# Chains of four adding DMAs for the scan's outputs, scans one step later beside the feed-forward, and low weight parts by DMA

## The edit

Three things. The `hc` of steps of the same parity are added in chains: in each 8 steps two chains of four, so TensorE transposes 10 sums instead of 17, with 22 adding DMAs instead of 15; the ring `hc` grows from 4 to 6 buffers. Unit k goes with scan step k - 2, and VectorE's order in a step is scan, scan, product, product instead of scan, product, scan, product; the output of sequence 0 is finished after the last `hid`. From chunk 7 on, ScalarE writes the negated rounded weight as well, and GpSimd starts a DMA that adds the weight onto it, instead of subtracting by an instruction.

```diff
-PAIRS = S // 2 - 1
-HS = 4
-SKIP = (4, N + 4)
+LEAD = 2
+CHAIN = 8
+LINKS = [s for s in range(S - 2) if s % CHAIN > 1]
+ENDS = [s for s in range(S - 2) if s % CHAIN >= CHAIN - 2 or s >= S - 4]
+HS = 6
+SKIP = (1, N + 1)
+
+def low_ins(m):
+    return sum(i % WS == m % WS for i in range(WS, m + 1))
+
+def links_upto(s):
+    return sum(i <= s and i % 2 == s % 2 for i in LINKS)
...
 # GpSimd: low_w
-                pool.tensor_tensor(wg_l[:, s, 0:n], w_r[:, s, 0:n], wg_h[:, s, 0:n].bitcast(F32), ALU.subtract)\
-                    .then_inc(wl_ready, 1)
+                if m < WS:
+                    pool.tensor_tensor(wg_l[:, s, 0:n], w_r[:, s, 0:n], wg_h[:, s, 0:n].bitcast(F32), ALU.subtract)\
+                        .then_inc(wl_ready, 1)
+                else:
+                    pool.dma_start(wg_l[:, s, 0:n].bitcast(F32), w_r[:, s, 0:n], accum_op=ALU.add)\
+                        .then_inc(wl_in[m % WS], 16)
...
-            def add_pair(p):
...
+            def add_link(s):
+                pool.wait_ge(hc_ready, KC * (s + 1))
+                if links_upto(s) > 1:
+                    pool.wait_ge(summed[s % 2], 16 * (links_upto(s) - 1))
+                if s - 2 in SKIP:
+                    pool.wait_ge(skip_in, 16 * (SKIP.index(s - 2) + 1))
+                pool.dma_start(hc[:, s % HS, :, :], hc[:, (s - 2) % HS, :, :], accum_op=ALU.add)\
+                    .then_inc(summed[s % 2], 16)
...
 # GpSimd: the loop over k
-                if k < S:
-                    drive(k)
+                if k >= LEAD:
+                    drive(k - LEAD + 1)
...
-                if k % 2 == 0 and k // 2 <= PAIRS:
-                    add_pair(k // 2 - 1)
+                if k - LEAD in LINKS:
+                    add_link(k - LEAD)
                 hidden(k)
...
 # ScalarE: high_w
+                if m >= WS:
+                    act.activation(wg_l[:, s, 0:n], w_r[:, s, 0:n], ACT.Copy, scale=-1.0)
                 act.activation(wg_h[:, s, 0:n], w_r[:, s, 0:n], ACT.Copy).then_inc(wh_ready, 1)
...
 # ScalarE: the loop over k (tanh first, then both decays, weights one unit earlier)
+                tanh(k)
...
+                if LEAD <= k < NF - 1:
+                    decay(k - LEAD + 1, 0)
...
+                if LEAD <= k < NF - 1:
+                    decay(k - LEAD + 1, 1)
                 for m in range(WS, CHUNKS):
-                    if first_k(m) - 2 == k:
+                    if first_k(m) - 3 == k:
                         high_w(m)
...
 # VectorE: the loop over k
-                s = k - 1
-                if s < S:
+                if k >= LEAD:
                     for kc in range(KC):
-                        scan(s, kc)
-                        weigh_h(s, kc)
-                        if k == 5:
-                            low_x(1, kc)
-                else:
-                    finish(0)
+                        scan(k - LEAD, kc)
+                    for kc in range(KC):
+                        weigh_h(k - LEAD, kc)
+                if k == 5:
+                    for kc in range(KC):
+                        low_x(1, kc)
                 weigh_up(k)
                 silu(k)
...
             hidden_last(NF - 1)
+            finish(0)
             finish(1)
...
 # TensorE: the loop over k
-                if k % 2 == 0 and k // 2 - 2 < PAIRS:
-                    turn_pair(k // 2 - 2)
-                if 2 * PAIRS <= k - 1 < S:
-                    turn_y(k - 1)
+                if k - 2 - LEAD in ENDS:
+                    turn_chain(k - 2 - LEAD)
+                if S - 2 <= k - LEAD < S:
+                    turn_y(k - LEAD)
```

More of the change, by code:

```diff
@@ L181, in build @@
         wl_ready = sem("wl_ready")
+        wl_in = sems("wl_in", WS)
         u_done = sem("u_done")
@@ L196, in build @@
         summed = sems("summed", 2)
-        pair_done = sem("pair_done")
+        chain_done = sem("chain_done")
         skip_ready = sem("skip_ready")
@@ L255, in load_w @@
                 if m >= WS:
-                    sp.wait_ge(wl_ready, m - WS + 1)
+                    if m - WS < WS:
+                        sp.wait_ge(wl_ready, m - WS + 1)
+                    else:
+                        sp.wait_ge(wl_in[m % WS], 16 * low_ins(m - WS))
                     sp.wait_ge(down_done, last_k(m - WS) + 1)
@@ L295, in _ @@
             sp.dma_start(A[:, :], alog).then_inc(alog_in, 16)
+            sp.dma_start(dsk[:, :], dskip).then_inc(dsk_in, 16)
             for m in range(1, 4):
@@ L307, in _ @@
                 load_w(m)
-            sp.dma_start(dsk[:, :], dskip).then_inc(dsk_in, 16)
             for k in range(1, NF):
-                s = k - 1
-                if s + 3 < S:
+                s = k - LEAD
+                if 0 <= s < S - 3:
                     load_b(s + 3)
@@ L407, in _ @@
                         low_w(m)
-                if k == 9:
+                if k == 10:
                     add_delta()
-                if k == 11:
+                if k == 13:
                     make_u()
-                if k - 1 in SKIP:
-                    add_skip(SKIP.index(k - 1))
-                if k % 2 == 0 and k // 2 <= PAIRS:
-                    add_pair(k // 2 - 1)
+                if k - LEAD in SKIP:
+                    add_skip(SKIP.index(k - LEAD))
+                if k - LEAD in LINKS:
+                    add_link(k - LEAD)
                 hidden(k)
@@ L554, in _ @@
             high_w(3)
-            normalise(TB, TB + 2)
             for k in range(1, NF):
-                if k < S:
-                    decay(k, 0)
+                tanh(k)
+                if k == 1:
+                    normalise(TB, NT)
+                if LEAD <= k < NF - 1:
+                    decay(k - LEAD + 1, 0)
                 if k == 7:
                     gates(1)
+                    take_z(0)
+                if LEAD <= k < NF - 1:
+                    decay(k - LEAD + 1, 1)
                 for m in range(WS, CHUNKS):
-                    if first_k(m) - 2 == k:
+                    if first_k(m) - 3 == k:
                         high_w(m)
-                tanh(k)
-                if k == 1:
-                    normalise(TB + 2, NT)
+                if k < 4:
+                    high_w(k + 3)
+                if k in SKIP:
+                    skip(SKIP.index(k))
                 if k == 4:
                     turned_x(1)
[L569 to L577, removed]
                     high_x(1)
@@ L586, in _ @@
                     soft_exp_both()
+                if k == 9:
                     soft_log_both()
@@ L689, in weigh_h @@
                     dve.wait_ge(c_in[s % 3], 16 * (s // 3 + 1))
-                    if s >= HS:
-                        dve.wait_ge(pair_done, s // 2 - 1)
+                    if s - HS in ENDS:
+                        dve.wait_ge(chain_done, ENDS.index(s - HS) + 1)
+                    elif s >= HS:
+                        dve.wait_ge(summed[s % 2], 16 * links_upto(s - HS + 2))
                 dve.tensor_tensor(hc[:, s % HS, kc, :], ps[:, DA + kc, :], cc[:, s % 3, :], ALU.mult)\
@@ L721, in finish @@
             def finish(b):
-                dve.wait_ge(pair_done, N // 2 if b == 0 else PAIRS)
+                dve.wait_ge(chain_done, sum(s < N * (b + 1) for s in ENDS))
                 if b:
@@ L833, in up @@
                 pe.wait_ge(xl_ready, KC * (b + 1))
-                pe.wait_ge(wl_ready, m + 1)
+                if m < WS:
+                    pe.wait_ge(wl_ready, m + 1)
+                else:
+                    pe.wait_ge(wl_in[m % WS], 16 * low_ins(m))
                 if k in (2, 3):
@@ L881, in turn, with turn_chain @@
                 return last
-            def turn_pair(p):
-                pe.wait_ge(summed[p % 2], 16 * (p // 2 + 1))
+            def turn_chain(s):
+                pe.wait_ge(summed[s % 2], 16 * links_upto(s))
                 for kc in range(KC):
-                    last = turn(2 * p + 1, kc)
-                last.then_inc(pair_done, 1)
+                    last = turn(s, kc)
+                last.then_inc(chain_done, 1)
             def turn_y(s):
@@ L921, in _ @@
             down(3)
-            turn_pair(0)
             for k in range(5, NF):
```

## What the kernel has to compute

```
xn = layernorm(x)
# branch 1: selective scan, D_INNER 256, D_STATE 16
x_dbl = xn @ W_xproj.T                    # 64 + 16 + 16 columns: delta, B, C
delta = softplus(delta @ W_dt.T + b_dt)
h[t] = exp(delta[t] * A) * h[t-1] + delta[t] * B[t] * xn[t]    # for each of the 16 states n
y[t] = sum_n h[t][n] * C[t][n] + D * xn[t]
# branch 2: shared swiglu (704 wide) with a sigmoid gate, and 8 experts (176 wide), top 2
out = x + y + sum_e C[t,e] * swiglu_e(xn) + sigmoid(xn @ Wsg) * swiglu_shared(xn)
```

## Baseline

| what | value |
|---|---|
| time, median of 3 runs | 201.55 us (201.54 to 201.74) |
| profiled execution | 201.49 us, span 199.0 us |
| TensorE busy (PE) | 187.0 us, 94% |
| VectorE busy (DVE) | 180.2 us, 91% |
| GpSimd busy (POOL) | 158.2 us, 80% |
| ScalarE busy (ACT) | 96.5 us, 49% |
| granted TensorE clock | 1.0 over the span |
| GpSimd's DMA queue (q0) | 9.44 MB, 25.4% of 16 engines' span |

### One profiled run, no edit

The page is one execution under the profiler, slowest core; times in us unless marked ns, Lnnn a source line. Parts: engine busy times, 40 slices in busy tenths (PEclk is TensorE's granted clock), DMA queues, the critical chain, the costliest instruction groups (busy, mean ns, idle before and its releaser), DMA issues. The chain is left out here.

```text
span 199.0 us, 2790 instructions
## 1 busy us (share of the span) xinstructions
PE 187.0 (94%) x874; PEld 147.2 (74%) x874; DVE 180.2 (91%) x265; ACT 96.5 (49%) x155; POOL 158.2 (80%) x113
## 2 busy tenths in 40 slices
PE   7689989799999999999999999999799999998983
PEld 2337767576877888787878888888588888886772
DVE  1889999999999979998999999999699999999952
ACT  2499865763446953443435446444243434433110
POOL 1145899999587969999989898996998989996200
PEclk9999999999999999999999999999999999999999
DMA  5924945658763798999794949599838394823033
GB/s 179 344 76 162 392 162 147 170 143 182 192 121 105 128 297 219 297 319 244 192 255 151 250 142 242 154 253 254 165 92 214 112 212 111 201 44 71 3 105 105
DMA packets 17480, 35.86 MB, mean 180 GB/s; under 512 B 2105, under 2 KB 4474, under 8 KB 17466
## 3 DMA queue, kind: packets, MB, share of 16 engines
q1 hardware_dynamic: 14202, 25.73, 40.3%
q0 software_dynamic: 2720, 9.44, 25.4%
q10 hardware_dynamic: 544, 0.52, 0.8%
HBM read 24.80 MB, written 1.18 MB: 131 GB/s over the span
## 5 line engine op out<-in xcount | busy, mean ns | idle before, releaser
L683 DVE TENSOR_TENSOR_SCAN ps<-ps,bx 128x512 f32<-128x512 f32 x64 | 78.2, 1222 | 2.5 <-POOL bx L351 2.5
L351 POOL TENSOR_TENSOR bx<-u,bb 128x1024 f32<-128x1024 f32 x31 | 78.8, 2542 | 0.0
L516 ACT ACTIVATE ps<-delta,A 128x512 f32<-128x512 f32 x64 | 44.3, 692 | 69.0 <-DVE hc L692 67.7
L871 PE MATMUL ps<-w_r,hid 128*128 128x256 f32 (+1 forms) x272 | 64.8, 381 | 3.0 <-POOL hid L365 2.3
L871 PEld LDWEIGHTS ps<-w_r,hid 128*128 128x128 f32 (+1 forms) x272 | 50.9, 189 | 13.6 <-issue 6.0
L827 PE MATMUL ps<-xh,wg_h 128*128 128x512 f32 x132 | 56.7, 429 | 2.1 <-DVE ag L712 0.9
L365 POOL TENSOR_TENSOR hid<-ag,qs 128x512 f32<-128x512 f32 (+1 forms) x33 | 47.7, 1444 | 12.4 <-DVE ag L712 12.0
L827 PE MATMUL ps<-xl,wg_h 128*128 128x512 f32 x132 | 52.1, 395 | 0.0
L827 PE MATMUL ps<-xh,wg_l 128*128 128x512 f32 x132 | 52.1, 395 | 0.0
L692 DVE TENSOR_TENSOR hc<-ps,cc 128x512 f32<-128x512 f32 x64 | 44.2, 691 | 2.4 <-PE ps L879 0.2
L827 PEld LDWEIGHTS ps<-xh,wg_h 128*128 128x128 f32 x132 | 24.8, 188 | 9.7 <-issue 5.0
(11 more groups left out here) (75 smaller groups left out, 85.0 us busy)
## 6 DMA issues: line engine op xcount, KB each, us to landing
bb<-rows SPq DMA_DIRECT2D x32, 256.0 KB, 4.5
cc<-rows SPq DMA_DIRECT2D x32, 256.0 KB, 4.2
hc<-hc POOLq DMA_DIRECT2D x15, 512.0 KB, 5.8
w_r<-w SPq DMA_DIRECT2D x17, 384.0 KB, 5.8
hc<-soft POOLq DMA_DIRECT2D x2, 512.0 KB, 6.8
out<-xt SPq DMA_DIRECT2D x3, 256.0 KB, 2.2
xt<-x SPq DMA_DIRECT2D x1, 512.0 KB, 4.8
delta<-soft POOLq DMA_DIRECT2D x1, 512.0 KB, 6.2
```

Source lines behind the costliest of these rows:

```text
L351: pool.tensor_tensor(bx[:, s % 2, :, :], u[:, :, tokens(b)], bs[:, None, :].to_broadcast([P, KC, L]), ALU.mult).then_inc(bx_ready, KC)
L516: act.activation(ps[:, DA + kc, :], delta[:, kc, tokens(b)], ACT.Exp, scale=A[:, kc * N + n:kc * N + n + 1]).then_inc(dA_ready, 1)
L683: dve.tensor_tensor_scan(ps[:, DA + kc, :], ps[:, DA + kc, :], bx[:, s % 2, kc, :], 0.0, ALU.mult, ALU.add).then_inc(scanned, 1)
L871: last = pe.matmul(acc(b)[:, j, :], units(hid, k)[:, j * P:(j + 1) * P], w_r[0:rows_used, m % WS, 2 * KC * P:], start=first and j % 2 == 0 ...
```

## On the chip

New time over old: 0.9958, so close to no change.

The changed kernel takes 201.08 us (median of 20 runs, 199.03 to 203.57), beside 201.68 us for the kernel before (20 runs, 201.3 to 202.51): a ratio of 0.9958, 95% interval 0.9941 to 0.9975. The ratio is over the fast runs alone: two executions of the changed kernel, of 202.77 and 203.57 us, were in a slower state. It is faster by 0.4%, where 3.1% was forecast. The profiled execution took 200.91 us, with a span of 198.8 us (before: 201.49 and 199.0).

The account below looks back on a forecast made before the run. VectorE was taken to bound the loop at 4.92 us a step, with TensorE and GpSimd close behind. 201.55 - 5.3 (31 steps) - 1.0 (start and end) = 195.3 us, range 192.3 to 199.0.

Parts of the forecast that it names:

- VectorE's step: VectorE's loop step: two scans in a row take 1.13 to 1.15 us each, about 0.23 us less a step, to 4.69 us.
- one group of eight transposes: TensorE: 7 of 17 groups go, 0.79 us each, 5.5 us in all, 0.17 us a step.
- The failed step: The 31 loop steps: VectorE, TensorE and GpSimd together give 4.75 us a step, 31 x 0.17 = 5.3 us less.
- GpSimd's own stream: GpSimd in the loop: 6.4 us more for adding DMAs, 4 us less for subtractions; stays near 4.7 us a step.
- GpSimd's queue as the rival: GpSimd's in-order queue: link waits or late low weights cost 1.5 us in most extra-DMA units, about 203 us; slower had 0.09.
- Start and end: Outside the loop: first scan about 4 us later, one 4.9 us step fewer, last scan fills VectorE's wait; about 1 us less.

## Looking back

### Why the forecast was right in its direction and wrong in its size

The forecast was 195.3 us, in a range of 192.3 to 199.0; the kernel took 201.08.

In what follows an interval is the distance from the start of one of the 32 scan steps to the next. A link is one adding DMA of a chain, a low part the remainder of a weight chunk, and B and C rows are the broadcasts that SyncE loads for each scan step.

**Main cause.** The change paid for shorter streams of TensorE and VectorE with DMA traffic, and thereby filled the DMA engines. GpSimd's DMA queue went from 9.44 to 15.60 MB, and the DMA share between 80 and 140 us from 0.81 to 0.86 up to 1.02 to 1.03. B rows then landed after 7.1 instead of 4.6 us and links after 8.2 instead of 6.1. Low parts came too late: TensorE stood 4.8 us in four waits that fit the landing of low parts, and VectorE's waits for the tanh of these products grew from 1.2 to 7.6 us. With the C rows' loads cut to an eighth, and every instruction and wait kept, the changed kernel took 196.94 us, 4.1 us less; it had none of the four waits, and VectorE waited 3.4 us for the tanh. Without these loads it took 195.96 us, 5.1 us less, while the same cut took only 0.7 us off the kernel before (200.89 us). So some 4 of the missing 5.8 us are DMA traffic that the kernel before had room for. The 2.5 us that an earlier issue of the low parts gave back (below) are probably largely the same ones, as the four waits are gone there too; the two are not to be added.

**VectorE's step.** Said: two scans in a row save about 0.23 us a step, to 4.69 us. Right in mechanism, a little more in size: 4.92 became 4.62 to 4.63 us. The first of the two products no longer waits for a scan that has only just ended, and two scans take 2.25 us to the next instruction, 1.13 each, where a product that waited for its scan had started 1.26 us after the scan's start. The Trainium skill ("VectorE: DVE Perf Modes", "The DRAIN you can't avoid") states that leaving out the semaphores between chained instructions doesn't shorten them. No run here left a wait out, so that is not tested; the waits are all kept, and only how long before them their instruction ended changed.

**TensorE.** Said: one group of eight transposes takes 0.79 us, and seven groups fewer shorten TensorE by 0.17 us a step. In the changed kernel a unit's products take 2.79 and 1.73 us, and a transposed group 0.87 on top: 4.52 or 5.39 us. With 2 groups in 8 units the mean is 4.74 us, and undisturbed steps of the changed kernel read 4.62, 4.63, 5.19 and 5.41 us. Right within 0.1 us a group. With a transposed group in every second unit, as before, TensorE would need 4.52 + 0.44 = 4.96 us a step, no less than VectorE's 4.92: two units take it 9.92 us in the trace before, so that it bounded that kernel as much as VectorE did. With chains of two and the low parts by subtraction TensorE was busy 30.00 of 30.00 us and the kernel took 199.75, so that VectorE's new order alone could not be cashed in in full.

**The failed step: 4.75 us a step from all three engines, 5.3 us less in all.** Measured, the 31 intervals took 1.98 us more, an error of 7.3 us. The sum priced an adding DMA as 0.9 us of GpSimd's issuing. It put at nothing the engines that carry it, although they were busy 0.81 to 0.86 already, and its landing, which in-order waits hang on. The intervals from 77 to 107 us took 5.3 us more than before (25.32 to 30.59 us), where 0.9 less was forecast: 6.1 us of the error. There a low part issued at 93.45 was wanted before it landed at 101.5, and the clock then fell for about 4 us; that interval took 7.48 us, and 4.63 us with the C rows cut. The undisturbed intervals did shrink (four of them from 21.27 to 18.68 us).

**What stays without the traffic.** Another part of that stretch is GpSimd's own stream. Said: it stays near 4.7 us a step. From one `bx` to the next it was 4.72 us in units with a link and a low part, but 6.5 us in the one unit with the extra product that makes `u` for sequence 1. The interval behind it took 6.77 to 7.52 us in every kernel with scans two units behind, with and without the C rows' loads, and 5.63 us before. With the C rows cut to an eighth GpSimd was busy 30.00 of 30 us from 80 to 110 us, VectorE 25.76.

**GpSimd's queue as the rival.** The named way to the other side was a link's wait for the link before, or a low weight that lands too late, 1.5 us in most units with an extra DMA. TensorE's waits that fit late low weights were four, of 4.8 us in all, not one in most units. Issuing them one unit earlier, with the same traffic, gave 198.58 us; doing them by subtraction gave 199.67. The ranges of these two overlap (198.09 to 199.6, 198.69 to 200.17), so that which is better is not settled. Both are below the 201.08 us of the change, so the change's placement of that DMA cost 1.4 to 2.5 us. Links hardly waited for each other. The whole of GpSimd's waits before links in the changed kernel is this:

```profile
POOL hc L395 <- DVE hc L718: 0.6, 1, 0.6
POOL hc L395 <- issue: 0.4, 1, 0.4
```

Chains of two instead of four took 200.95 us, no different from the change.

**Start and end.** Said: the first scan about 4 us later, one step fewer ahead of the last full unit, 1 us less together. Measured: the first scan 1.25 us later, the part from the last scan step on 3.43 us shorter, 2.2 us less together. The start cost less than was said and the end saved less, with 1.2 us in the kernel's favour. The scan now fills the time in which VectorE waited for TensorE at the end (1.95 us before, 0.38 after). These 2.2 us are more than the whole measured gain. The first six intervals gave back 1.4 us (33.37 to 34.77); they did so in every kernel with the new lead, to 34.73 to 34.88, with and without the C rows' loads, so that C rows' traffic is not their cause. In the changed kernel VectorE waited there 1.3 us for `bx`, 0.6 us for a tanh and 0.7 us for nothing that the profile shows; what lies behind that was not tried.

### What to carry to other kernels

Before moving arithmetic or sums into adding DMAs, read the DMA share of the stage where they will run, not of the whole span: here, at 0.81 to 0.86, the engines had no room for 6 MB more, and the B rows' loads landed later as well. Price such a DMA by its landing time under that load, and issue it a full landing ahead of its reader; one unit earlier was worth 2.5 us here, and gave the fastest of the kernels that do all the work (198.58 us). When three engines are within a few per cent of each other, a gain on one counts only down to the next one's stream, so work out all of them per step, with the DMA engines as a fourth, and look for the single unit that has extra work.

### What the runs showed of the hardware beyond the expected

The DMA engines were full at 252 to 270 GB/s by the profile's count in stretches with many adding DMAs. The Trainium skill ("DMA: Bandwidth & Descriptors", "Where 436 GB/s comes from") gives 435 GB/s as the ceiling of the fabric for transfers within SBUF; full engines here stayed far below it. The traffic is mixed (24.80 of 42.01 MB are read from HBM), and how the profile counts an adding DMA's second read was not tried.

One wait of 1.95 us on TensorE was followed by 3.8 us at a granted clock of 0.55, with products at 0.43 instead of 0.23 us. The short stall cost nearly as much again afterwards (4.58 instead of 2.79 us for the next twelve products). The length of a wait does not tell by itself: behind waits of 1.85 us (C rows cut to an eighth) and 2.60 us (low parts one unit earlier) the clock fell to 0.50 as well, while behind waits of 2.05 us (subtraction) and 2.04 us (subtraction and chains of two) it stayed at 1.00. Nor does the fall alone explain the change's time: the kernels with the waits of 1.85 and 2.60 us took 196.94 and 198.58 us. Over the 20 executions of the changed kernel, the seven with a mean granted clock of 0.997 or more had a median of 200.34 us, the other thirteen one of 201.65.
